# Gated cross-attention: scores from Q and K rows in their own order, four heads on 32 partitions, in two pairs of quarters

**Profile.** One profiled execution on the slowest core, in us unless ns is written; L12 is line 12 of the kernel. 1 busy time (PEld: TensorE's weight loads), 2 busy tenths in 40 slices (PEclk: granted clock), 3 DMA queues, 4 the chain that ended last, 5 costly groups with the idle time before them and its releaser, 6 DMA issues.

```text
span 315.1 us, 7809 instructions
## 1 busy us (share of the span) xinstructions
PE 280.0 (89%) x2502; PEld 207.8 (66%) x2502; DVE 252.4 (80%) x732; ACT 189.1 (60%) x347; POOL 108.3 (34%) x109
## 2 busy tenths in 40 slices
PE   7199399999999999999999999999999498778864
PEld 6168277777777777777777777777776365555642
DVE  4989958868876886886886788668896999999983
ACT  6141157657757656765765775675558757767640
POOL 6843810400130130040022011046020778888872
PEclk9669689999999999999999999999999879999997
DMA  4607620671483275168048327117400001111112
GB/s 121 161 8 152 140 62 19 129 188 26 87 186 82 62 153 137 29 129 185 9 92 186 74 62 164 35 24 153 86 3 3 0 0 33 33 33 33 34 35 67
DMA packets 33828, 25.33 MB, mean 80 GB/s; under 512 B 3280, under 2 KB 33680, under 8 KB 33808
## 3 DMA queue, kind: packets, MB, share of 16 engines
q1 hardware_dynamic: 33808, 25.07, 35.2%
HBM read 6.71 MB, written 2.10 MB: 28 GB/s over the span
## 4 chain that ended last, share of the span: by engine, by line
PE 64%; DVE 18%; POOL 7%; issue 5%; ACT 2%; DMA 1%; DVEq 1%; SPq 0%; POOLq 0%; ACTq 0%
PE ps_s L683 10%; PE ps_o L708 10%; PE ps_st L691 10%; PE ps_st L693 8%; DVE pair_sum L1132 4%; POOL rms L465 4%; PE ps_p L629 3%; DVE neg_max L919 3%; DVE invalid L857 2%; PE ps_p L646 2%; PE ps_t L718 2%; PE ps_p L660 2%; PE ps_p L676 2%; PE ps_p L661 2%; POOL k_slots L455 2%
## 5 line engine op out<-in xcount | busy, mean ns | idle before, releaser
L919 DVE TENSOR_REDUCE neg_max<-ps_s 128x4 bf16<-128x480 f32 x128 | 83.5, 654 | 26.4 <-PE ps_s L683 23.2
L544 ACT ACTIVATE probs<-ps_st 120x512 f32<-120x512 f32 x128 | 76.1, 595 | 27.8 <-PE ps_st L693 26.5
L683 PE MATMUL ps_s<-k_slots,q_rows 128*128 128x480 f32 x128 | 60.8, 475 | 5.3 <-DVE neg_max L919 5.2
L693 PEld LDWEIGHTS ps_st<-ident_b,neg_max 128*120 128x120 bf16 x512 | 48.4, 133 | 19.0 <-issue 3.5
L691 PE MATMUL ps_st<-q_slots,k_rows 128*120 128x512 f32 x128 | 60.0, 468 | 0.4 <-DMA q_slots<-q_rows 0.2
L693 PE MATMUL ps_st<-ident_b,neg_max 128*120 128x128 bf16 x512 | 49.6, 219 | 0.0
L407 POOL TENSOR_TENSOR rstd<-var_eps,minus_half 128x4 f32<-128x4 f32 x8 | 8.2, 1020 | 116.2 <-DVE var_eps L878 116.2
L708 PE MATMUL ps_o<-probs,v_blocks 120*32 120x128 f32 x1024 | 43.3, 280 | 1.1 <-ACT probs L544 0.3
L455 POOL TENSOR_TENSOR k_slots<-v_blocks,q_rows 128x512 fp32r<-128x512 f32 x24 | 33.8, 1438 | 15.5 <-DVE q_rows L1126 15.5
L708 PEld LDWEIGHTS ps_o<-probs,v_blocks 120*32 120x32 f32 x1024 | 23.4, 109 | 14.0 <-ACT probs L544 6.1
L683 PEld LDWEIGHTS ps_s<-k_slots,q_rows 128*128 128x128 f32 x128 | 24.4, 191 | 12.0 <-DVE neg_max L919 7.2
(11 more groups left out here) (181 smaller groups left out, 567.2 us busy)
## 6 DMA issues: line engine op xcount, KB each, us to landing
q_slots<-q_rows SPq DMA_DIRECT2D x64, 128.0 KB, 2.5
k_slots<-k_rows SPq DMA_DIRECT2D x64, 120.0 KB, 2.4
xs<-in_x SPq DMA_DIRECT2D x8, 256.0 KB, 4.4
context_in<-in_ctx SPq DMA_DIRECT2D x8, 240.0 KB, 4.5
mask_in<-in_mask_Bx1x1xS_ik SPq DMA_DIRECT2D x8, 225.0 KB, 4.0
out<-xs SPq DMA_DIRECT2D x7, 256.0 KB, 2.3
wu_raw<-in_L_ffn_w_up SPq DMA_DIRECT2D x1, 256.0 KB, 5.7
wd_raw<-in_L_ffn_w_down SPq DMA_DIRECT2D x1, 256.0 KB, 7.4
```

What stands on the lines that cost most here:

```text
L544: act.activation(probs[:, g].rearrange("p j s -> p (j s)"), ps_st[g % 2][0:KV, :], ACT.Exp, scale=SCALE).then_inc(exp_ok, 1)
L683: pe.matmul(ps_s[g % 2][:, 0:J * KV], q_rows[par][:, g, b * S:(b + 1) * S], k_slots[b // 2][:, g, :, b % 2, :], start=True, stop=True).the ...
L693: mm = pe.matmul(bank[:, j * S:(j + 1) * S], neg_max[:, b % 2, J * g + j:J * g + j + 1].to_broadcast([S, KV]), ident_b[:], start=False, st ...
L919: dve.tensor_reduce(neg_max[:, b % 2, J * g:J * g + J], ps_s[g % 2][:, 0:J * KV].rearrange("p (j k) -> p j k", j=J), AX.X, ALU.max, negate ...
```

**Old kernel.**

| | before |
|---|---|
| median time | 315.8 us |
| span of the profiled execution | 315.1 us |
| TensorE matmuls busy | 280.0 us, 89% |
| VectorE busy | 252.4 us, 80% |
| ScalarE busy | 189.1 us, 60% |
| GpSimd busy | 108.3 us, 34% |
| longest chain, by engine | TensorE 64%, VectorE 18%, GpSimd 7%, issue 5% |
| longest chain, by line | L683 10%, L708 10%, L691 10%, L693 8% |
| TensorE busy, 135 to 185 us | 49.74 of 50 us, granted clock 1.00 |
| VectorE, ScalarE busy, 135 to 185 us | 38.49, 32.73 us |

**Reference program.**

```python
Q = (layernorm(x) @ Wq.T + bq)      # 32 x 128 x 128
K = (ctx @ Wk.T + bk)               # 32 x 120 x 128
V = (ctx @ Wv.T + bv)
scores = einsum('bhqd,bhkd->bhqk', Q, K) / sqrt(8)
scores = where(mask == 0, -inf, scores)
att = softmax(scores) @ V           # heads side by side again
x = x + tanh(g_xattn) * att
y = layernorm(x)
h = gelu(ternary_linear(y, w_up))   # RMS norm, then weights in {-1, 0, 1}
x = x + tanh(g_ffn) * ternary_linear(h, w_down)
```

**Modification.** Q and K are no longer split and selected. The columns of the transposed weights are permuted, so that K and Q come out with quarter r (four heads) on partitions 32r to 32r+31. DMAs spread them by head: K, rounded, into the rounded block-diagonal `k_diag`, Q into the float32 block-diagonal `q_diag`; nine DMAs a quad instead of 16. The scores for the maximum are a rounded product over 32 rows, and a second product over 4 rows adds -1e30 at the masked keys; the scores by key are a float32 product over 32 rows. A mask enters the exponential through its bias, so the context is only transposed. Two quarters (two banks) share one maximum, one exponential and one release; the products with V are float32 as before, in four column groups, now in two sets of eight. The feed-forward part keeps its operations and gets tiles and banks of its own.

```diff
-        q_hi = sb("q_hi", [128, NB * S], F32R)
-        q_lo = sb("q_lo", [128, NB * S], F32R)
-        k_hi = sb("k_hi", [128, NB * KV], F32R)
-        k_lo = sb("k_lo", [128, NB * KV], F32R)
-        q_rows = [sb(f"q_rows{p}", [128, G, NB * S], F32R) for p in range(2)]
-        k_rows = [sb(f"k_rows{p}", [128, G, NB, KV], F32R) for p in range(2)]
-        q_slots = [sb(f"q_slots{p}", [128, G, J, NB // 2, S], F32R) for p in range(2)]
-        k_slots = [sb(f"k_slots{p}", [128, G, J, NB // 2, KV], F32R) for p in range(2)]
-        v_store = [sb(f"v_blocks{p}", [128, NB, H, VC]) for p in range(2)]
-        v_blocks = [v[0:KV] for v in v_store]
+        q_all = sb("q_all", [128, NB * S])
+        k_all = [sb(f"k_all{p}", [128, NB * KV]) for p in range(2)]
+        q_round = [sb(f"q_round{p}", [128, NB * S], F32R) for p in range(2)]
+        q_diag = [sb(f"q_diag{p}", [128, R, NB * S]) for p in range(2)]
+        k_diag = [sb(f"k_diag{p}", [128, R, NB * KV], F32R) for p in range(2)]
+        v_blocks = [sb(f"v_blocks{p}", [KV, NB, H, VC]) for p in range(2)]
         neg_max = sb("neg_max", [S, 2, H], BF16)
-        p_store = sb("probs", [128, G, J, S])
...
+        probs = sb("probs", [KV, R, R, S])
...
-        ps_s = [psum(f"ps_s{i}", [128, 512]) for i in range(2)]
-        ps_st = [psum(f"ps_st{i}", [128, 512]) for i in range(2)]
+        ps_k = psum("ps_k", [128, R * 512])
+        ps_q = psum("ps_q", [128, PAIRS * 512])
         ps_o = psum("ps_o", [128, 512])
-        ps_t = psum("ps_t", [128, 512])
-        ps_p = [psum(f"ps_p{i}", [128, 512]) for i in range(2)]
+        ps_p = psum("ps_p", [128, 512])
+        k_bank = [ps_k[:, r * 512:(r + 1) * 512] for r in range(R)]
+        down_bank = ps_q[:, 0:512]
+        back_bank = ps_q[:, 512:1024]
...
+        task_at = {(0, 0): KP, (0, 1): XT, (1, 0): QP, (2, 0): VP, (3, 0): CT}
+        first_bank_of = {CT: k_bank[0], KP: k_bank[1], VP: k_bank[2], XT: ps_p[:], QP: k_bank[3]}
+        first_tasks = (CT, KP, VP, XT, QP)
...
+            def spread_k(q, par):
+                sp.wait_ge(k_ok, q + 1)
+                for n in range(R):
+                    sp.dma_start(k_diag[par][n::R, n, :].bitcast(F32), k_all[par][n::R, :]).then_inc(kdiag_ok[par], 16)
+            def spread_q(q, par):
+                sp.wait_ge(q_ok, q + 1)
+                sp.dma_start(q_round[par][:].bitcast(F32), q_all[:]).then_inc(qdiag_ok[par], 16)
+                for n in range(R):
+                    sp.dma_start(q_diag[par][n::R, n, :], q_all[n::R, :]).then_inc(qdiag_ok[par], 16)
...
+            def masks(q, par):
+                pool.tensor_copy(masked_quad[par][:], masked[:, bass.ds(q, 1), :].rearrange("p o k -> p (o k)")) \
+                    .then_inc(mquad_ok, 1)
+            def exp_biases(q, par):
+                pool.tensor_copy(exp_bias_quad[par][:], exp_bias[:, bass.ds(q * NB, NB)]).then_inc(bquad_ok, 1)
+            def value_ones(par):
+                pool.memset(bass.AP(v_blocks[par], 16, [[NB * H * VC, KV], [2 * VC, NB * H // 2], [VC + 1, 2]]), 1.0) \
+                    .then_inc(vones_ok, 1)
...
             def step(k, par, ahead):
                 q = 2 * k + par
                 for b in range(NB):
                     t = NB * q + b
+                    if b == 0:
+                        act.wait_ge(bquad_ok, q + 1)
+                    for u in range(PAIRS):
+                        act.wait_ge(st_ps, PAIRS * t + u + 1)
+                        act.activation(probs[:, 2 * u:2 * u + 2].rearrange("p r n s -> p (r n s)"),
+                                       ps_k[0:KV, u * 1024:(u + 1) * 1024], ACT.Exp,
+                                       bias=exp_bias_quad[par][:, b:b + 1], scale=SCALE).then_inc(exp_ok, 1)
+                        task = task_at.get((b, u))
+                        if task == CT:
+                            if ahead == 2:
+                                evacuate(task, q + 2, par, ps_p[:])
+                        elif task and ahead:
+                            evacuate(task, q + 1, 1 - par, ps_p[:])
...
-            def scores(t, b, par, g, first=False):
-                if g >= 2 or not first:
-                    pe.wait_ge(max_ok, G * t + g - 1)
-                pe.matmul(ps_s[g % 2][:, 0:J * KV], q_rows[par][:, g, b * S:(b + 1) * S],
-                          k_slots[b // 2][:, g, :, b % 2, :], start=True, stop=True).then_inc(s_ps, 1)
-            def shifted(t, b, par, g):
-                pe.wait_ge(exp_ok, EXP0 + G * t + g - 1)
-                pe.wait_ge(max_ok, G * t + g + 1)
-                bank = ps_st[g % 2][0:KV, :]
-                pe.matmul(bank, k_rows[par][:, g, b, :], q_slots[b // 2][:, g, :, b % 2, :], start=True, stop=False)
-                for j in range(J):
-                    mm = pe.matmul(bank[:, j * S:(j + 1) * S],
-                                   neg_max[:, b % 2, J * g + j:J * g + j + 1].to_broadcast([S, KV]),
-                                   ident_b[:], start=False, stop=(j == J - 1))
+            def by_query(b, par, u):
+                for r in (2 * u, 2 * u + 1):
+                    rows = slice(32 * r, 32 * r + 32)
+                    pe.matmul(ps_q[:, (r % 2) * 512:(r % 2) * 512 + R * KV], q_round[par][rows, b * S:(b + 1) * S],
+                              k_diag[par][rows, :, b * KV:(b + 1) * KV], start=True, stop=False)
+                for r in (2 * u, 2 * u + 1):
+                    rows = slice(32 * r, 32 * r + NB)
+                    mm = pe.matmul(ps_q[:, (r % 2) * 512:(r % 2) * 512 + R * KV],
+                                   ident_b[rows, 32 * r + b:32 * r + b + 1].to_broadcast([NB, S]),
+                                   masked_quad[par][rows, :].rearrange("p (o k) -> p o k", o=1).to_broadcast([NB, R, KV]),
+                                   start=False, stop=True)
+                mm.then_inc(s_ps, 1)
+            def by_key(b, par, u):
+                for r in (2 * u, 2 * u + 1):
+                    rows = slice(32 * r, 32 * r + 32)
+                    pe.matmul(k_bank[r][0:KV], k_all[par][rows, b * KV:(b + 1) * KV],
+                              q_diag[par][rows, :, b * S:(b + 1) * S], start=True, stop=False)
+            def shift(b, u):
+                for r in (2 * u, 2 * u + 1):
+                    for n in range(R):
+                        mm = pe.matmul(k_bank[r][0:KV, n * S:(n + 1) * S],
+                                       neg_max[:, b % 2, R * r + n:R * r + n + 1].to_broadcast([S, KV]),
+                                       ident_b[:], start=False, stop=(n == R - 1))
                 mm.then_inc(st_ps, 1)
-            def products(t, q, b, par, g):
-                pe.wait_ge(exp_ok, EXP0 + G * t + g + 1)
-                if g == 0:
-                    pe.wait_ge(o_ok, O0 + t)
-                    if b == 0:
-                        pe.wait_ge(v_ok, (G + 2) * (q + 1))
-                half_of = slice(0, S) if g < 3 else slice(S, 2 * S)
-                for j in range(J):
-                    mm = pe.matmul(ps_o[32 * j:32 * j + 32, half_of], v_blocks[par][:, b, J * g + j, :],
-                                   probs[:, g, j, :], start=(g in (0, 3)), stop=(g in (2, 3)))
-                if g == 3:
-                    mm.then_inc(o_ps, 1)
+            def products(b, par, u):
+                for a in range(2):
+                    for j in range(J):
+                        h = 8 * u + 2 * j + a
+                        mm = pe.matmul(ps_o[32 * j:32 * j + 32, u * S:(u + 1) * S], v_blocks[par][:, b, h, :],
+                                       probs[:, h // R, h % R, :], start=(a == 0), stop=(a == 1))
+                return mm
...
+                    for u in range(PAIRS):
+                        pe.wait_ge(max_ok, PAIRS * t + u + 1)
+                        shift(b, u)
+                    turn_back(t)
+                    if more:
+                        if b == 3:
+                            pe.wait_ge(mquad_ok, q + 2)
+                            pe.wait_ge(kdiag_ok[npar], 16 * R * (k + par + 1))
+                            pe.wait_ge(qdiag_ok[npar], 16 * (R + 1) * (k + par + 1))
+                        by_query(nb, npar, 0)
+                    next_task(task_at.get((b, 0)), k, par, ahead)
+                    if ahead == 0 and b == 2:
+                        pe.wait_ge(tern_ok, 1)
+                        for c in range(FC):
+                            mm = pe.transpose(ps_p[:, c * 128:(c + 1) * 128], tern[:, 0, c * 128:(c + 1) * 128], ident[:])
+                        mm.then_inc(ternt_ps, 1)
+                    if ahead == 0 and b == 3:
+                        pe.wait_ge(tern_ok, 2)
+                        for c in range(FC):
+                            mm = pe.transpose(down_bank[:, c * 128:(c + 1) * 128], tern[:, 1, c * 128:(c + 1) * 128],
+                                              ident[:])
+                        mm.then_inc(ternt_ps, 1)
+                    pe.wait_ge(exp_ok, EXP0 + PAIRS * t + 1)
```

(162 more changed lines are left out.)

543 lines of the change are left out of this document (143 added, 400 removed).

**Forecast.** TensorE was taken to pace the attention loop: 32 batches each 0.8 us shorter save 26 us, the start 11 us; 315.8 - 26 - 11 is about 279, plus 2 us for new waits, 281 us, range 267 to 304.

**Effect.** New time over old: 1.010, so slower.

The changed kernel takes 319.3 us (median of four, 319.2 to 319.4) against 315.7 us before: 1.010 times the time, 95% interval 1.006 to 1.0135. It became slower by one per cent where 281 us was forecast.

The account below looks back on a forecast made before the run.

Parts of the forecast that it names:

- the price of the new batch: Attention loop, TensorE: the new pieces of a batch add up to 5.7 us, against 6.54 us in the old loop.
- What TensorE gains: Attention loop: the selecting products of 380 ns each, 16 a quad, go with their evacuations.
- What TensorE pays: Attention loop: four float32 products by key make 1.8 us in overlapping pairs; eight rounded ones by query make 0.9 us.
- The mis-sized terms: TensorE's batch: by key 1.8 us, by query 0.9, shifts 0.9, V 1.1, turning back 0.2, preparation 0.8.
- Row strips overlap: Products on different 32-row strips overlap in pairs; if not, a batch takes 8.4 us and the kernel about 365 us.
- The chain fits under TensorE: Attention loop: a maximum over 960 columns takes about 1.2 us and runs under products by key.
- The start: Before the loop: its start at 39 us comes some 11 us sooner, without the `invalid` stall and row selection.

**Why the prediction was wrong.**

The main cause: TensorE's work for one batch did not get shorter, 6.53 us before (26.12 / 4) and 6.70 us after (26.82 / 4). Preparation became 0.7 us shorter, and the batch itself 0.9 us longer, for the scores by key are now float32. The step that failed is the price of the new batch: the prediction added bare pieces up to 5.7 us, set this against the 6.54 us that the old loop was measured to take, and called the difference a saving of 26 us.

- *What TensorE gains.* Right in kind. Preparation for a batch fell from 1.69 to 0.98 us (the batch of a full quad less that of the last quad, which has no preparation: 6.53 - 4.84 us before, 6.70 - 5.72 us after). This is an estimate, since both batches of the last quad hold about 0.3 us of waits; by the starts in the timeline of six full quads the changed kernel has 1.07 us of preparation and 5.63 us of the rest. Cutting the old kernel's selecting products to 8 columns made it 12 us faster (303.7 us), so they were on the path.
- *What TensorE pays.* The batch itself grew from 4.84 to 5.72 us. The four scores by key of a batch, rounded, were worth 0.22 to 0.33 us each in the old kernel's timeline, about 1.1 us; in float32 on strips they are worth 2.00 us. A float32 pair is worth 1.05 us ahead of V's products, and 0.42 us when Q and K are rounded; with that alone the kernel took 293.9 us. The prediction had the price of float32 (1.8 us for two pairs), but never set it beside the old kernel's.
- *The mis-sized terms.* Here the sum failed. All pieces were priced as in a stream of their own kind: 0.9 for shifts, 0.9 by query, 1.8 by key, 1.1 for V, 0.2 for turning back, 0.8 for preparation, several of them without a row. (By the 0.13 us a record that it starts from, a float32 product of 512 columns, eight such records, is 1.04 us and not 0.9; alone, a round of them took 0.89 us.) In the batch they were 0.94, 1.17, 2.00, 1.15, 0.32 and 1.06, 6.64 us together, 0.94 us more. The changed kernel goes between the whole array, row strips and column strips seven times in a batch with a preparing product. A pair of strip products in turn with eight whole-array products took 1.60 us a round where the parts alone took 1.35, so 0.13 us a boundary. Moving one product so that two boundaries a batch went, with the same work, made a quad 1.50 us shorter, 26.82 to 25.32 us, 0.19 us a boundary; that kernel took 304.4 us, 15 us less, 9 of them in six quads and 6 at the start, where the clock stayed up. Seven boundaries are then 0.9 to 1.3 us, enough for the 0.94 us. The old kernel's 6.54 us held its boundaries, four a batch, already. The Trainium skill (TensorEngine Tiling (Array Packing), Key Properties) says that a change of tiling mode drains TensorE and gives no price; the 0.13 us here agrees.
- *Row strips overlap.* Right. Four float32 products on four strips took 0.89 us a round, as two did; with the pairs forced onto one strip each pair took 1.90 instead of 1.05 us, and the kernel 478 us. The Trainium skill (TensorE: Matmul & The Clock Gate, Part 3: Packing small matmuls) says so, with 3.07 times for four strips; here it is 4 times, four rounded ones in the 0.25 us of one.
- *The chain fits under TensorE.* Right for the changed kernel: a maximum took 1.16 us, and leaving out TensorE's product that masks the scores ahead of the maximum shortened a quad by 1.75 us of the 2.1 us that its rows hold.
- *The start.* 11 us sooner was forecast, and the second group of the first batch came 13.5 us sooner. But after TensorE had waited for its first Q and K, the granted clock was 0.50 from about 25 to 41 us. With more products of no use in those waits the clock stayed at 1.00, and the stretch from the second group to the first Q product of the loop took about 8.7 us instead of 15.9: 7 us had gone there. That kernel took 311.9 us. No term of the prediction had the clock.

The sum: -13.5 us at the start, +7 us by the clock, +0.88 x 32 = +28 us in the batches, -0.71 x 28 = -20 us of preparation, +1 us in the feed-forward part: about +2.5 us, and the two profiled spans differ by 2.3 us. Of the 38 us above the forecast, (26.82 - 22.8) x 8 = 32 us lie in the loop (22.8 is four times 5.7) and 7 us in the clock; the smaller terms about cancel.

Why the clock stayed at 1.00 in the profiles of some kernels with the same set-up (no mask product, four strips) is open. The waits alone do not decide it: without the mask product TensorE was busy 3.13 of 5 us from 20 to 25 us, less than the 3.61 us of the changed kernel, and the clock stayed up.

What the change made possible is larger than what it did: with all four strips at once, no mask product, the clock kept up by more warm-up, and ScalarE's evacuation of the preparing product moved behind the second exponential, the kernel took 269.7 us, 0.854 of the time before. There the 0.95 us of a second block by key goes; without the moved evacuation the same kernel waited for the exponential and took 292.1 us.

**What to carry to other kernels.**

Compare like with like: price a new stream from starts to starts in a trace that mixes the same kinds of products, or add the boundaries, before it is set against a measured loop. Where products use a quarter of the array's rows, issue all the strips together where the banks that they write are free, and keep products of one array shape next to each other. When a piece of the pacing engine goes, look next at what an evacuation makes the second of two exponentials wait for.

**What was not expected of the hardware.**

Four float32 products on four row strips take as long as two, 0.89 us a round. A change of array shape costs TensorE 0.13 to 0.14 us in a block by itself, and 0.19 us in the loop. And TensorE's clock can stand at its lower level while TensorE is busy all the time: with the products by key on one strip at a time it was 0.50 through 60 to 100 us, with 40.00 of 40 us busy, and it was 1.00 in the same loop with two strips at once.
